# Rotating the projected heads before their bias, and adding the rotated bias from a small table

### What is the reference?

```python
# for q with (qn_w, qn_b) and for k with (kn_w, kn_b)
q = (q - mean(q)) * rsqrt(var(q) + 1e-5) * w + b
q = q * cos + rotate_half(q) * sin        # rotate_half(x) = concat(-x2, x1)
```

### Which lines change?

VectorE's z0 goes unchanged to TensorE, which rotates it; VectorE multiplies the rotated tile, in the accumulation bank, by the sine. GpSimd multiplies z0 by the cosine and then adds a 128 x 32 table, ropeb, repeated over sequences. There is one table for queries and one for keys, holding bias * cos + rotated bias * sin. One small matmul (two columns) and five small VectorE operations make the tables. ScalarE's addition of the bias is gone. VectorE's last addition takes both operands from SBUF. The order of the loops on VectorE and TensorE is changed with it.

```diff
--- before.py
+++ after.py
@@ -199,6 +199,8 @@
         cw = sb("cw", [P, 3, NJ, E])
         cwT = sb("cwT", [E * LR, TOK])
         facc = sb("facc", [P, NJ, D])
+        rotb = sb("rotb", [P, 2])
+        ropeb = sb("ropeb", [P, 2, S])
         avals = vx[:, :, :].rearrange("p n d -> p (n d)")[:, 0:NJ * AH * AD].rearrange("p (j n) -> p j n", j=NJ)
         aprobT = bass.AP(tensor=qblk[:, 0, 0, 0, 0:1].tensor, offset=0, ap=[[XG * B * 4 * S, P], [AH * P, NJ], [P, AH], [1, P]])
 
@@ -284,7 +286,7 @@
         d_ctx = [ctx.enter_context(nc.semaphore(f"d_ctx{b}")) for b in range(B)]
 
         sems("d_attn", "d_ffn",
-             "a_wmean", "a_wc", "a_proj", "a_sq", "a_var", "a_rstd", "a_z0", "a_z", "a_rot", "a_bias", "a_sin", "a_rope",
+             "a_wmean", "a_wc", "a_proj", "a_sq", "a_var", "a_rstd", "a_z0", "a_z", "a_rot", "a_rb", "a_t2", "a_rope",
              "a_vproj", "a_vev", "a_score", "a_sub", "a_exp", "a_zero", "a_pt", "a_pv", "a_oT", "a_oTd", "a_o",
              "f_gate", "f_sub", "f_exp", "f_cw", "f_cwps", "f_cwT", "f_h", "f_act", "f_y", "f_acc", "f_b2")
         sems("d_lw", "l_w", "l_stat", "l_max", "l_scale", "l_kv", "l_hi", "l_rest", "l_gxps", "l_gx",
@@ -431,12 +433,14 @@
                 .then_inc(sem["xb_ready"], 1)
             for m in range(8):
 
-                z, zcos = (T[:, k + m % 2, :].rearrange("p (n s) -> p n s", s=S) for k in (8, 10))
-                pool.wait_ge(sem["a_bias"], m + 1)
+                z0, z1, t1 = (T[:, k + m % 2, :].rearrange("p (n s) -> p n s", s=S) for k in (6, 8, 10))
+                pool.wait_ge(sem["a_z0"], m + 1)
+                step(pool.tensor_tensor(z1, z0, pat(cst[:, C_COS:C_COS + S], [[0, 2 * B], [1, S]]), ALU.mult))
+                if m == 0:
+                    pool.wait_ge(sem["a_rb"], 2)
                 if m >= 2:
                     pool.wait_ge(sem["a_rope"], m - 1)
-                pool.tensor_tensor(zcos, z, pat(cst[:, C_COS:C_COS + S], [[0, 2 * B], [1, S]]), ALU.mult) \
-                    .then_inc(sem["a_z"], 1)
+                pool.tensor_tensor(t1, z1, pat(ropeb[:, m // 4, :], [[0, 2 * B], [1, S]]), ALU.add).then_inc(sem["a_z"], 1)
 
             pool.wait_ge(sem["l_stat"], 1)
             pool.partition_all_reduce(lall[:, :], ltop[:, :], P, REDUCE.max).then_inc(sem["l_max"], 1)
@@ -569,20 +573,11 @@
                 act.activation(avals[:, n // 2, (n % 2) * 512:(n % 2) * 512 + 512], bank[4 + n][:, :], ACT.Copy) \
                    .then_inc(sem["a_vev"], 1)
 
-            def a_biased(m):
-                act.wait_ge(sem["a_z0"], m + 1)
-                if m >= 2:
-                    act.wait_ge(sem["a_z"], m - 1)
-                act.activation(T[:, 8 + m % 2, :], T[:, 6 + m % 2, :], ACT.Identity, bias=v("aqb" if m < 4 else "akb")) \
-                   .then_inc(sem["a_bias"], 1)
-
-            for m in range(10):
+            for m in range(9):
                 if m < 8:
                     a_square(m)
-                if 1 <= m <= 8:
+                if m >= 1:
                     a_rstd(m - 1)
-                if m >= 2:
-                    a_biased(m - 2)
             for j in range(NJ):
                 act.wait_ge(sem["a_sub"], j + 1)
                 act.activation(T[:, 4 + j, :], T[:, 2 + j, :], ACT.Exp)
@@ -908,6 +903,8 @@
                 if b >= 2:
                     x_heads(b - 2)
 
+            dve.wait_ge(sem["a_rot"], 1)
+            step.mark(dve.tensor_copy(rotb[:, :], bank[2][:, 0:2]))
             dve.wait_ge(sem["x_oT"], B)
             dve.tensor_scalar(oT[:, :], oT[:, :], v("bv"), None, ALU.add).then_inc(sem["x_oT"], 1)
             dve.wait_ge(sem["xb_ready"], 1)
@@ -918,6 +915,7 @@
 
             dve.wait_ge(sem["x_res"], 1)
             layernorm(1, xres)
+            cos = pat(cst[:, C_COS:C_COS + S], [[0, 2 * B], [1, S]])
             sin = pat(cst[:, C_SIN:C_SIN + S], [[0, 2 * B], [1, S]])
 
             def by_time(t):
@@ -927,7 +925,8 @@
 
                 dve.wait_ge(sem["a_rstd"], m + 1)
                 if m >= 2:
-                    dve.wait_ge(sem["a_bias"], m - 1)
+                    dve.wait_ge(sem["a_z"], m - 1)
+                    dve.wait_ge(sem["a_rot"], m)
                 dve.scalar_tensor_tensor(out=T[:, 6 + m % 2, :], in0=bank[QK[m % 3]][:, :],
                                          scalar=v("aqw" if m < 4 else "akw"), in1=T[:, 4 + m % 2, :],
                                          op0=ALU.mult, op1=ALU.mult).then_inc(sem["a_z0"], 1)
@@ -935,25 +934,30 @@
             def a_sine(m):
 
                 p = m % 2
-                dve.wait_ge(sem["a_z0"], m + 1)
-                if m >= 2:
-                    dve.wait_ge(sem["a_rot"], m - 1)
-                dve.scalar_tensor_tensor(out=by_time(T[:, 12 + p, :]), in0=by_time(T[:, 6 + p, :]),
-                                         scalar=v("aqb" if m < 4 else "akb"), in1=sin, op0=ALU.add, op1=ALU.mult) \
-                   .then_inc(sem["a_sin"], 1)
+                dve.wait_ge(sem["a_rot"], m + 2)
+                dve.tensor_tensor(by_time(T[:, 12 + p, :]), by_time(bank[4 + p][:, :]), sin, ALU.mult) \
+                   .then_inc(sem["a_t2"], 1)
 
             def a_rope(m):
 
                 p = m % 2
-                dve.wait_ge(sem["a_rot"], m + 1)
                 dve.wait_ge(sem["a_z"], m + 1)
-                dve.tensor_tensor(kT[:, m * 512:(m + 1) * 512], bank[4 + p][:, :], T[:, 10 + p, :], ALU.add) \
+                dve.wait_ge(sem["a_t2"], m + 1)
+                dve.tensor_tensor(kT[:, m * 512:(m + 1) * 512], T[:, 10 + p, :], T[:, 12 + p, :], ALU.add) \
                    .then_inc(sem["a_rope"], 1)
 
+            for k in range(2):
+                step.mark(dve.tensor_scalar(ropeb[:, k, :], cst[:, C_SIN:C_SIN + S], rotb[:, k:k + 1], None, ALU.mult))
+            step.sync()
+            for k in range(2):
+                ins = dve.scalar_tensor_tensor(out=ropeb[:, k, :], in0=cst[:, C_COS:C_COS + S], scalar=v("akb" if k else "aqb"),
+                                               in1=ropeb[:, k, :], op0=ALU.mult, op1=ALU.add)
+                ins.then_inc(sem["a_rb"], 1)
             for m in range(9):
+                if m >= 1:
+                    a_sine(m - 1)
                 if m < 8:
                     a_z0(m)
-                    a_sine(m)
                 if m >= 1:
                     a_rope(m - 1)
             dve.wait_ge(sem["l_w"], 4)
@@ -1445,6 +1449,8 @@
                 if 1 <= b <= B:
                     for g in range(XG):
                         x_transpose((b - 1) * XG + g)
+            pe.matmul(bank[2][:, 0:2], cst[:, C_ROT:C_ROT + P], pat(v("aqb"), [[2, 2]]), start=True, stop=True) \
+              .then_inc(sem["a_rot"], 1)
             pe.wait_ge(sem["x_oT"], B + 1)
             for j in range(NJ):
                 ins = pe.matmul(bank[6][:, j * D:(j + 1) * D], oT[:, j * P:(j + 1) * P], wx[:, 3 * D:4 * D],
@@ -1474,10 +1480,10 @@
                   .then_inc(sem["a_var"], 1)
 
             def a_rot(m):
-                pe.wait_ge(sem["a_sin"], m + 1)
+                pe.wait_ge(sem["a_z0"], m + 1)
                 if m >= 2:
-                    pe.wait_ge(sem["a_rope"], m - 1)
-                pe.matmul(bank[4 + m % 2][:, :], cst[:, C_ROT:C_ROT + P], T[:, 12 + m % 2, :], start=True, stop=True) \
+                    pe.wait_ge(sem["a_t2"], m - 1)
+                pe.matmul(bank[4 + m % 2][:, :], cst[:, C_ROT:C_ROT + P], T[:, 6 + m % 2, :], start=True, stop=True) \
                   .then_inc(sem["a_rot"], 1)
 
             def a_vproj(n):
@@ -1485,13 +1491,13 @@
                 pe.matmul(bank[4 + n][:, :], xnT[:, (n // 2) * P:(n // 2 + 1) * P], wqkv[:, at:at + 512],
                           start=True, stop=True).then_inc(sem["a_vproj"], 1)
 
-            for m in range(11):
+            for m in range(10):
                 if m < 8:
                     a_proj(m)
                 if 1 <= m <= 8:
                     a_var(m - 1)
-                if m >= 3:
-                    a_rot(m - 3)
+                if m >= 2:
+                    a_rot(m - 2)
             pe.wait_ge(sem["a_rope"], 8)
             for j in range(NJ):
                 for h in range(AH):
```

### Where does the old version spend its time?

One profiled execution on the slowest core, in us unless ns is written; L12 is line 12 of the kernel. 1 busy time (PEld: TensorE's weight loads), 2 busy tenths in 40 slices (PEclk: granted clock), 3 DMA queues, 4 the chain that ended last, 5 costly groups with the idle time before them and its releaser, 6 DMA issues.

```text
span 657.1 us, 20737 instructions
## 1 busy us (share of the span) xinstructions
PE 557.8 (85%) x8469; PEld 426.5 (65%) x8469; DVE 470.8 (72%) x1829; ACT 311.0 (47%) x910; POOL 167.3 (25%) x209
## 2 busy tenths in 40 slices
PE   6968769769997999999999999966998898889847
PEld 4635545368875888888888888854655664666435
DVE  2867639865345777777777777752888998998882
ACT  2768729226556334444443444335545554554501
POOL 4245624127000000000000000005357346644700
PEclk9969979599995555555555555557988998999896
DMA  8900000010002000000000000000000000000000
GB/s 317 421 8 2 1 5 1 2 47 1 1 6 90 4 4 3 5 4 3 4 5 3 4 3 5 4 2 0 1 0 2 0 1 1 0 1 0 1 0 8
DMA packets 6255, 16.05 MB, mean 24 GB/s; under 512 B 2656, under 2 KB 3432, under 8 KB 5648
## 3 DMA queue, kind: packets, MB, share of 16 engines
q1 hardware_dynamic: 5744, 14.47, 6.0%
q10 hardware_dynamic: 416, 0.26, 0.1%
HBM read 14.60 MB, written 0.13 MB: 22 GB/s over the span
## 4 chain that ended last, share of the span: by engine, by line
PE 42%; DVE 31%; ACT 14%; issue 10%; POOL 2%; DMA 1%; DVEq 0%; ACTq 0%
PE bank L1715 7%; PE bank L1621 6%; PE bank L1783 6%; ACT esp L671 3%; PE bank L1551 3%; PE bank L1564 2%; DVE ssum L1164 2%; ACT a L658 2%; ACT e L673 2%; DVE w L1219 2%; DVE rz L1199 2%; DVE opre L1140 2%; DVE asp L1154 2%; DVE opre L1143 2%; DVE opre L1141 2%
## 5 line engine op out<-in xcount | busy, mean ns | idle before, releaser
L1621 PE MATMUL bank<-esp,qblk 128*128 128x1 f16 (+1 forms) x2048 | 66.6, 166 | 11.9 <-ACT esp L671 11.9
L1621 PEld LDWEIGHTS bank<-esp,qblk 128*128 128x128 f16 x2048 | 61.2, 104 | 17.3 <-ACT esp L671 17.3
L470 POOL MEMSET ctxT<- 128x128 f32 x1 | 0.3, 316 | 277.6 <-DVE xres L1206 277.6
L1621 PE MATMUL bank<-hsp,kT 128*128 128x2 f16 x2048 | 63.5, 166 | 2.0 <-DVE hsp L1192 1.9
L1621 PEld LDWEIGHTS bank<-hsp,kT 128*128 128x128 f16 x2048 | 59.5, 104 | 2.2 <-issue 2.2
L658 ACT ACTIVATE a<-opre 128x4 f32<-128x4 f32 x64 | 13.1, 205 | 80.6 <-DVE opre L1143 80.6
L1232 DVE SCALAR_TENSOR_TENSOR T<-bank,bct,T 128x256 f32<-128x256 f32 x112 | 46.4, 473 | 2.2 <-PE bank L1796 2.2
L1219 DVE TENSOR_TENSOR_SCAN qblk<-ctxT,bank 128x512 f32<-128x512 f32 x32 | 37.7, 1209 | 5.7 <-PE bank L1783 5.3
L665 ACT ACTIVATE gact<-bank,lgate 128x16 f32<-128x16 f32 x64 | 17.6, 275 | 46.4 <-PE bank L1621 46.4
L1219 DVE TENSOR_TENSOR_SCAN w<-kT,bank 128x512 f32<-128x512 f32 x32 | 37.6, 1206 | 1.1 <-PE bank L1783 1.1
L1783 PE MATMUL bank<-maskb,T 128*128 128x512 f32 x64 | 37.4, 712 | 0.5 <-ACT T L743 0.5
(11 more groups left out here) (326 smaller groups left out, 1403.7 us busy)
## 6 DMA issues: line engine op xcount, KB each, us to landing
w<-in_w_dram SPq DMA_DIRECT2D x2, 2048.0 KB
ctxT<-in_ctxT_dram SPq DMA_DIRECT2D x8, 256.0 KB, 6.2
wqkv<-in_qkvT_dram SPq DMA_DIRECT2D x1, 1536.0 KB, 12.1
w<-in_mw_dram SPq DMA_DIRECT2D x1, 1024.0 KB, 5.1
lw<-in_lw_dram SPq DMA_DIRECT2D x1, 960.0 KB, 25.0
rows<-in_rows_dram SPq DMA_DIRECT2D x1, 772.0 KB, 9.5
wqkv<-in_fw_dram SPq DMA_DIRECT2D x1, 532.0 KB, 3.5
T<-in_mask_dram SPq DMA_DIRECT2D x1, 512.0 KB, 6.0
```

The source lines that it names most:

```text
L1621: return pe.matmul(out, lhsT, rhs, start=start, stop=stop, skip_group_check=True)
```

### How fast was the old version?

| quantity | value |
|---|---|
| time, median of 3 runs | 655.56 us |
| lowest and highest | 653.63 and 659.21 us |
| the profiled execution: its own time | 659.21 us |
| the profiled execution: span in the trace | 657.1 us |
| busy: PE / DVE / ACT / POOL | 557.8 / 470.8 / 311.0 / 167.3 us |
| first z0 of the stage starts; scores start | 97.47; 119.45 us |

### Did it help?

Change in run time: +0.68%.

| quantity | before | after |
|---|---|---|
| time, median (7 runs each) | 653.94 us | 659.65 us |
| lowest and highest | 653.48, 659.21 us | 658.29, 660.52 us |
| profiled execution: span | 657.1 us | 657.7 us |
| first z0 ends | 98.22 us | 95.29 us |
| first score matmul starts | 119.45 us | 119.98 us |

The ratio of after to before is 1.0068, with a 95% interval from 1.0042 to 1.0094. The change makes the kernel about 0.7% slower, some 4.5 us (0.0068 x 654). The medians of the table lie further apart, 5.7 us, and the means of the 7 runs 4.6 us (654.96 and 659.51); the one run of before at 659.21 us pulls its mean up. The spans differ by only 0.6 us, because the traced execution of before was one of its slowest (659.21 us against a median of 653.94). The two traces must therefore be compared by stages.

What follows compares the result with a forecast made beforehand. GpSimd was to pace the stage: from 98.3 us, eight tiles of 2.64 us and a 0.7 us addition end at 120.1, about 0.7 us lost; a copy adds 0.1. So +0.8 on 655.6 gives 656.4 us, range 652.8 to 659.6.

Steps and rivals of the forecast that it cites:

- TensorE paces the stage before, at 2.58 us a tile: Middle of the stage before the change: TensorE's projection, sum of squares and rotation start 0.86 us apart, 2.58 us a tile.
- GpSimd becomes the pacing engine: Stage after the change: GpSimd's two dependent passes, 2.64 us a tile, slightly exceed TensorE's 2.58; first pass starts at 98.3 us.
- VectorE keeps three operations of about 0.7 us each for a tile: VectorE in the changed stage: three operations of about 0.7 us each remain for a tile.
- A tile costs GpSimd 2.64 us: two passes of 1.27 and 0.1 for the hand-over: GpSimd in the changed stage: two dependent passes make 2.54 us, with an estimated 0.1 us hand-over 2.64 us a tile.
- The second pass on GpSimd might be quicker, about 1.0 us: Strongest way to the other side: TensorE and VectorE pace again, the shorter tail counts, about 654 us; no separate chance given.
- The rotation leaves the tail, and nothing is gained by it: End of the stage: the 2.09 us rotation behind the last sine product goes, but GpSimd's passes run longer, gaining nothing.
- The copy ahead of the stage costs 0.1 us: Path before the stage: VectorE's small copy for the rotated bias, ahead of the attention output's bias, adds an estimated 0.1 us.

### Why was the prediction right in its direction and too small in its size?

The prediction was 656.4 us, a loss of 0.8 us that stays within 1%. The measured loss is a ratio of 1.0068 (1.0042 to 1.0094), about 4.5 us: slower, within 1%, but more than five times the size. The measured median of 659.65 us sits at the upper edge of the predicted range, 652.8 to 659.6 us. The prediction had no collision in it, so that the time still came out at the edge of the range, and not far beyond it, is luck.

**The main cause.** The change gives GpSimd two passes of a tile instead of one, which takes away all of its slack, and it makes VectorE's last addition an addition of two SBUF tiles, which collides with a GpSimd pass: whichever of the two starts second takes longer. Each then holds up the other: passes of 1.27 us become 1.60 to 1.65, an addition of 0.68 us becomes 1.75, and a tile takes 3.05 us instead of 2.58. From the end of the first z0 to the first score matmul the stage grew from 20.46 or 21.23 us (two traces of the kernel before) to 24.69 us. TensorE's granted clock was 1.00 in the stage after the change and in the second of these traces. With the sine product kept in the accumulation bank, so that the addition read only one SBUF tile, all passes were back at 1.27 us, the stage took 21.75 us and the ratio to before was 1.0028 (0.9998 to 1.0058). So 2.94 of the 3.5 to 4.2 us are the collision. That edit also made TensorE wait for the last addition before it wrote a bank again; with that wait alone changed, the stage took 24.70 us. The rule that the Trainium skill gives in "SBUF — State Buffer", section "Who interferes with whom", says the same of two SBUF inputs against a GpSimd instruction that reads SBUF, and the trace agrees in kind. In size the runs show a little less than a full block, in which the later operation would do nothing until the first has ended. The addition started 0.07 us behind a pass and ended 0.55 us after it, 0.13 us less than its undisturbed 0.68. Passes that lay over an addition for 0.47 and 0.52 us were lengthened by 0.33 and 0.38 us, 0.14 us less.

**TensorE paces the stage before, at 2.58 us a tile.** Right: the second trace of the kernel before has z0 starting every 2.58 us, and without GpSimd's second pass the stage went back to that pace and to 20.80 us. But VectorE had no slack either: its three operations filled the 2.58 us, because the old sine product took about 1.28 us instead of 0.75 in most tiles, where it met a GpSimd pass. At the end of the stage the last two rotations waited 1.4 and 0.9 us for a sine product.

**GpSimd becomes the pacing engine.** Right: after the change its passes fill the chain of waits, and it was busy for 21.0 of the stage's 23 us. Its first pass started 0.08 us behind the first z0, as predicted.

**VectorE keeps three operations of about 0.7 us each for a tile.** Wrong for four of the eight additions, which took 1.73 to 1.75 us. They made the next z0 late, and GpSimd waited 0.21 us for it in every two tiles.

**A tile costs GpSimd 2.64 us: two passes of 1.27 and 0.1 for the hand-over.** This step failed: it is the term that was mis-sized. Undisturbed, the pair takes 2.58 us (measured with the product in the bank, 0.04 us more than two passes of 1.27), the same as TensorE's three matmuls, and disturbed 3.05. I took the 1.27 us from passes that had always been undisturbed. The trace of before already held the warning on the other side: there the sine product, which read two operands in SBUF, took 1.19 to 1.70 us instead of 0.75 in the six tiles where it met a GpSimd pass. The prediction never looked at how those durations spread. With 2.64 us a tile the prediction came to 21.9 us from the first z0 to the scores. That is close to the 21.75 us measured without the collision, partly because two small errors cancel: the eight pairs took 20.69 us there, not 21.12, and 0.29 us between the last pass, the addition and the scores had not been counted. What it left out is the collision, 0.47 us for a tile.

**The second pass on GpSimd might be quicker, about 1.0 us.** It was not: 1.27 us, the same as the first.

**The rotation leaves the tail, and nothing is gained by it.** Right: the last GpSimd pass (117.61 to 119.21 us) and the addition now end the stage.

**The copy ahead of the stage costs 0.1 us.** Too much: from the start of VectorE's last reduction to the start of its next operation on the path it is 0.44 us after, and 0.41 and 0.40 us in the two traces of before. The tables themselves ran while VectorE waited for ScalarE.

**What is left.** Without the collision the stage is still 0.5 to 1.3 us longer than before, and 0.95 us longer than with the second pass left out (20.80 us). That is what a second pass in the chain still costs; the timed ratio of the run without the collision (0.9998 to 1.0058) doesn't exclude that it is nothing. The stage's growth (3.5 to 4.2 us) accounts for most of the 4.5 us. Whether something outside of the stage adds to it can't be settled from single traces. The part behind the start of the scores took 537.7 us after the change, and 537.7 and 534.4 us in the two traces of the unchanged kernel.

### What carries over to other kernels?

Before giving GpSimd more work, look at what VectorE does beside it: if one of its operations reads two SBUF tiles, neither engine's duration can be taken from rows in which they did not meet. One operand in an accumulation bank removed the collision at almost no cost in this stage (the addition took 0.69 us against an undisturbed 0.68, the product 0.70 against 0.69). The collisions that cost nothing here were those of engines that did not pace the stage. They became time when GpSimd was filled up, so a sum that fills an engine to the pace of the bottleneck (2.64 against 2.58 us) should carry a margin for it.

### What did the runs show of the hardware?

An addition of two SBUF tiles of 128 x 512 took 0.68 us when it started ahead of a GpSimd pass and 1.75 us when it started 0.07 us behind the start of one; the GpSimd pass took 1.27 us in the second case and 1.65 us in the first. The same addition with one operand in a bank took 0.69 us in all eight tiles, with GpSimd busy beside it, and VectorE's multiplication from the bank into the bank took 0.70 us against 0.69 us into SBUF. VectorE's operation that adds a bias and multiplies two SBUF operands is held up like the addition: in the unchanged kernel the six sine products that started inside a GpSimd pass ended 0.54 to 0.55 us behind it. The unchanged kernel's span was 657.1 us in one trace and 651.1 us in another; 3.2 us of that lay behind the start of the scores and 2.0 us ahead of the first z0.
